# A vision tower's expert stage: the output bias goes from TensorE to GpSimd, and the last image's second layer goes in two banks

**Profiler page.** How to read it: one execution, slowest core, us unless ns; L and a number is a source line. 1 busy time by engine, 2 the same in 40 slices (tenths; PEclk the granted TensorE clock), 3 DMA queues, 4 the chain that set the end, 5 groups by cost and what they waited for, 6 DMA issues and landing times.

```text
span 540.0 us, 13327 instructions
## 1 busy us (share of the span) xinstructions
PE 501.9 (93%) x4530; PEld 419.4 (78%) x4530; DVE 385.4 (71%) x705; ACT 333.6 (62%) x519; POOL 322.1 (60%) x459
## 2 busy tenths in 40 slices
PE   7999778999999999999999989997888999999996
PEld 5687666787778777877787777775667989999996
DVE  5368544768668867877887677787668868778764
ACT  1350223476767677767776786666577767787772
POOL 4001323477687768677877767683476585776760
PEclk8799999999999999999999999999789999999999
DMA  8600034386765686758687855867113544444421
GB/s 246 212 2 0 0 56 63 70 129 120 118 123 117 105 130 109 114 103 134 110 124 135 136 103 97 130 134 195 39 60 138 192 143 157 146 167 174 153 83 39
DMA packets 75375, 62.17 MB, mean 115 GB/s; under 512 B 7312, under 2 KB 70848, under 8 KB 75328
## 3 DMA queue, kind: packets, MB, share of 16 engines
q1 hardware_dynamic: 74480, 61.37, 52.1%
q10 hardware_dynamic: 848, 0.19, 0.2%
HBM read 23.52 MB, written 4.19 MB: 51 GB/s over the span
## 4 chain that ended last, share of the span: by engine, by line
PE 77%; DVE 7%; ACT 6%; issue 4%; DVEq 2%; POOL 1%; SPq 1%; DMA 1%; ACTq 0%; POOLq 0%
PE PO L1441 8%; PE S L1418 5%; PE PM L1318 4%; PE PM L1522 4%; PE S L1391 4%; PE S L1318 4%; PE S L1319 4%; PE S L1320 4%; PE PM L1320 4%; PE PM L1319 4%; PE PO L1318 3%; PE S L1387 3%; PE PO L1319 3%; PE PO L1320 3%; PE PO L1351 3%
## 5 line engine op out<-in xcount | busy, mean ns | idle before, releaser
L493 POOL TENSOR_SCALAR_AFFINE_SELECT PT<-PT 128x512 f32<-128x512 f32 x128 | 78.4, 636 | 64.6 <-ACT PT L806 64.6
L806 ACT ACTIVATE PT<-S 128x1536 f32<-128x1536 f32 x64 | 92.7, 1448 | 9.1 <-PE S L1422 8.5
L1127 DVE TENSOR_REDUCE mx<-S 128x4 f32<-128x1024 f32 x64 | 76.7, 1198 | 27.6 <-PE S L1391 27.6
L1441 PE MATMUL PO<-PT,Va 128*32 128x256 f32 (+1 forms) x1024 | 55.9, 337 | 5.1 <-POOL PT L493 5.1
L451 POOL TENSOR_TENSOR QR<-QF,QB 128x512 f32<-128x512 f32 x32 | 37.0, 1157 | 34.9 <-ACT QB L763 34.4
L1103 DVE RECIPROCAL SC<-SC 128x256 f32<-128x256 f32 x32 | 55.6, 1736 | 0.1
L1441 PEld LDWEIGHTS PO<-PT,Va 128*32 128x32 f32 x1024 | 27.3, 110 | 27.3 <-issue 8.0
L1130 DVE TENSOR_REDUCE mx<-S 128x4 f32<-128x512 f32 x64 | 43.4, 678 | 5.8 <-PE S L1407 5.7
L784 ACT COPY OS<-PO 128x512 f32<-128x512 f32 x32 | 18.7, 586 | 40.6 <-PE PO L1441 40.6
L855 ACT ACTIVATE S<-S,farena 128x256 f32<-128x256 f32 x64 | 26.0, 445 | 27.4 <-PE S L1320 27.3
L1318 PE MATMUL PM<-xTH,w1H 128*128 128x256 f32 x128 | 38.9, 304 | 3.9 <-DVE xTL L1111 3.6
(11 more groups left out here) (207 smaller groups left out, 1512.9 us busy)
## 6 DMA issues: line engine op xcount, KB each, us to landing
QK<-QB SPq DMA_DIRECT2D x192, 128.0 KB, 3.9
farena<-in_wx SPq DMA_DIRECT2D x16, 515.0 KB, 4.0
farena<-in_wx SPq DMA_DIRECT2D x16, 512.0 KB, 3.7
hN<-in_x SPq DMA_DIRECT2D x8, 512.0 KB, 9.1
AU<-OS SPq DMA_DIRECT2D x32, 128.0 KB, 3.9
SC<-OS SPq DMA_DIRECT2D x32, 128.0 KB, 3.6
out_h<-fin SPq DMA_DIRECT2D x15, 256.0 KB, 2.1
QK<-mB SPq DMA_DIRECT2D x64, 4.0 KB
```

What stands on the lines that cost most here:

```text
L493: pool.affine_select(out=v, in_=v, compare_op=ALU.is_ge, fill=0.0, base=0, pattern=[[0, GH], [1, P]], channel_multiplier=-1).then_inc(s_se ...
L806: nc.scalar.activation(PT[:, g, :], S2[:, :], ACT.Exp, scale=float(D) ** -0.5).then_inc(s_exp, 1)
L1127: dve.tensor_reduce(m[:, 1, :], S1[:, 0:1024].rearrange("p (h q) -> p h q", h=GH), AX, ALU.max).then_inc(s_mx, 1)
L1441: ins = mm(dst, vb[:, kt, h, :, :].rearrange("p d c -> p (d c)"), pr, start=(kt == 0), stop=(kt == 1), skip_group_check=True)
```

**Timings so far.**

| | before |
|---|---|
| median of 3 runs | 540.66 us (540.22 to 544.34) |
| the profiled execution | 541.78 us, span 540.0 us |
| PE busy | 501.9 us (93%) |
| DVE / ACT / POOL busy | 385.4 / 333.6 / 322.1 us |

**Reference program.**

```python
h = hidden_states                       # (16, 256, 256), after LayerNorm
sel = argmax(softmax(gelu(h[:, -1] @ Wp1 + bp1) @ Wp2 + bp2))
g = gelu(h @ W1[sel] + b1[sel])         # 256 -> 512
reasoned = g @ W2[sel] + b2[sel]        # 512 -> 256
out = reasoned @ Wo + bo                # bo: 256 values, the output bias
result = x + (h + 0.3 * out)            # x: the block's input, residual
```

**Modification.** The two bias matmuls of each image go, with the tiles that fed them. VectorE now makes 0.3 x bias once, and GpSimd adds it to the residual of each image (`output_bias`, one tensor_tensor of 128 x 512 float32, placed between `deviation` and `split_1`); `ffn_fin` waits for that addition. At the end of attention the loads of two experts are issued one slot later, ScalarE's residual base and bias copy come after a slot instead of in its middle, VectorE's base of image 2 comes after the first two output steps, and ScalarE's router step comes between two halves of a gelu. For the last image the two halves of the second layer's output go to two PSUM banks and are handed on one by one, and the output product runs half by half.

```diff
@@ -182,9 +182,6 @@
         wo_sb = carve(CH * E)
         bo_b = carve(E)
         bo_s = carve(E)
-        bo_r = carve(P).bitcast(BF16)
-        bo_k = carve(P).bitcast(BF16)
-        ones_k = carve(P // 2).bitcast(BF16)
         fmean = carve(TT)
         fneg = [carve(TT) for _ in range(2)]
         fone = [carve(TT) for _ in range(2)]
@@ -294,6 +291,7 @@
         f_ge = sem("f_ge")
         f_gh = sem("f_gh")
         f_wo = sem("f_wo")
+        f_bo = sem("f_bo")
         f_u = sem("f_u")
         f_g = sem("f_g")
         f_d = sem("f_d")
@@ -526,11 +524,20 @@
                 pool.tensor_tensor(fneg[b], fmean, rstd[:, b, :], ALU.mult).then_inc(f_rstd, 1)
                 pool.tensor_scalar(fone[b], rstd[:, b, :], 1.0, None, ALU.add).then_inc(f_rstd, 1)
 
+            def output_bias(n):
+
+                need(pool, f_base, (n + 1) * TT)
+                pool.sem_inc(s_turn, 1)
+                h = hN[:, bass.ds(n * TT, TT), :]
+                pool.tensor_tensor(h, h, bo_s.rearrange("p (o e) -> p o e", o=1).to_broadcast([P, TT, E]),
+                                   ALU.add).then_inc(f_bo, 1)
+
             def ffn(n, b, m):
 
                 split_2(n + 1, 1 - b)
                 if not isinstance(n, int) or n + 3 < B:
                     deviation(n + 3, 1 - b)
+                output_bias(n + 1)
                 if not isinstance(n, int) or n + 2 < B:
                     split_1(n + 2, b)
 
@@ -551,8 +558,11 @@
             last_slot(slot, UNITS)
             normalise(UNITS + 1, B, UNITS + 1)
             split_2(1, 1)
+            pool.wait_ge(f_wo, 1)
+            output_bias(0)
             split_1(2, 0)
             deviation(3, 1)
+            output_bias(1)
             ffn(1, 1, 0)
             router(1, 1)
             for n in range(2, 4):
@@ -662,10 +672,9 @@
                 if u == 26:
                     sp.wait_ge(f_idr, 16)
                     load_1(0, 0, expert(0))
-                if u == 27:
+                if u == 28:
                     load_1(1, 1, expert(1))
                     load_2(0, 0, expert(0))
-                if u == 28:
                     load_2(1, 1, expert(1))
                 if u == 30:
                     load_1(2, 0, expert(2))
@@ -858,13 +867,15 @@
                     need(act, f_ge, n * 4 + 2 * (j + 1))
                     nc.scalar.copy(gH[b][:, half_], g_ps(b, half_)).then_inc(f_gh, 1)
 
-            def ffn(n, b, m):
+            def ffn(n, b, m, step=None):
 
                 ffn_xh(n + 1, 1 - b)
                 split_2(n + 1, 1 - b, m + b)
                 if not isinstance(n, int) or n + 2 < B:
                     ffn_xn(n + 2, b)
-                ffn_gelu(n + 1, 1 - b)
+                ffn_gelu(n + 1, 1 - b, (0,))
+                router(1, step)
+                ffn_gelu(n + 1, 1 - b, (1,))
                 if not isinstance(n, int) or n + 2 < B:
                     split_1(n + 2, b, m + 1)
                     biases(n + 2, b, m + 1)
@@ -876,9 +887,6 @@
                 if u == 29:
                     ffn_base(0, 0)
                     split_1(1, 1, 0)
-                if u == 30:
-                    ffn_base(1, 1)
-                    biases(0, 0, 0)
                 if u == 31:
                     split_2(0, 0, 0)
 
@@ -893,6 +901,9 @@
                     ffn_xn(1, 1)
                 if u == 29:
                     ffn_xh(1, 1)
+                if u == 30:
+                    ffn_base(1, 1)
+                    biases(0, 0, 0)
 
             prologue(act, synth, slot)
             def router(part_, step):
@@ -916,10 +927,8 @@
             ffn_gelu(2, 0)
             split_1(3, 1, 1)
             biases(3, 1, 1)
-            for n in range(2, 4):
-                ffn(n, n % 2, n // 2)
-                if n == 3:
-                    router(1, 3)
+            for n, step in ((2, None), (3, 3)):
+                ffn(n, n % 2, n // 2, step)
             images(act, ffn, B - 1, done=4)
 
         @block.vector
@@ -1200,7 +1209,7 @@
             def ffn_fin(n, b, m):
 
                 need(dve, f_y, n + 1)
-                need(dve, f_base, (n + 1) * TT)
+                need(dve, f_bo, n + 1)
                 need(dve, f_out[b], m * 16)
                 for tt in range(TT):
                     f = fin[b][:, tt * E:(tt + 1) * E]
@@ -1227,25 +1236,25 @@
 
             def last_image(n, b, m):
 
+                def parts(bank, c, t0, count):
+                    dve.tensor_scalar(rH[b][:, c * S + t0:c * S + t0 + count], bank[:, t0:t0 + count],
+                                      WB[b][:, FT + c:FT + c + 1], None, ALU.add)
+                    dve.drain()
+                    dve.scalar_tensor_tensor(out=rL[b][:, c * S + t0:c * S + t0 + count], in0=bank[:, t0:t0 + count],
+                                             scalar=WB[b][:, FT + c:FT + c + 1],
+                                             in1=rH[b][:, c * S + t0:c * S + t0 + count],
+                                             op0=ALU.add, op1=ALU.subtract).then_inc(f_r, 1)
+
+                need(dve, f_d, n + 1)
+                need(dve, f_y, n - 1)
+                parts(PO, 0, 0, S)
+                need(dve, f_d, n + 2)
                 for tt in range(TT):
-                    if tt == 0:
-                        need(dve, f_d, n + 1)
-                        need(dve, f_wb, n + 1)
-                        need(dve, f_y, n - 1)
-                    for c in range(CH):
-                        t0 = c * S + tt * P
-                        dve.tensor_scalar(rH[b][:, t0:t0 + P], PO[:, t0:t0 + P],
-                                          WB[b][:, FT + c:FT + c + 1], None, ALU.add)
-                    dve.drain()
-                    for c in range(CH):
-                        t0 = c * S + tt * P
-                        dve.scalar_tensor_tensor(out=rL[b][:, t0:t0 + P], in0=PO[:, t0:t0 + P],
-                                                 scalar=WB[b][:, FT + c:FT + c + 1], in1=rH[b][:, t0:t0 + P],
-                                                 op0=ALU.add, op1=ALU.subtract).then_inc(f_r, 1)
+                    parts(PM, 1, tt * P, P)
                 need(dve, f_out[b], m * 16)
                 for tt in range(TT):
                     need(dve, f_y, n + 1 + tt)
-                    need(dve, f_base, (n + 1) * TT)
+                    need(dve, f_bo, n + 1)
                     dve.scalar_tensor_tensor(out=fin[b][:, tt * E:(tt + 1) * E],
                                              in0=y_ps(b ^ tt)[:, tt * E:(tt + 1) * E], scalar=0.3, in1=h_row(n, tt),
                                              op0=ALU.mult, op1=ALU.add).then_inc(f_fin, 1)
@@ -1270,19 +1279,10 @@
 
             def output_parts():
 
-                dve.memset(ones_k, 1.0)
-                dve.memset(bo_k, 0.0)
-                dve.tensor_copy(bo_r, bo_b)
                 dve.tensor_copy(woH, wo_sb)
+                dve.tensor_scalar(bo_s, bo_b, 0.3, None, ALU.mult)
                 dve.drain()
-                dve.tensor_copy(bo_k[0:1, :], bo_r[0:1, :])
-                tt_(bo_s, bo_b, bo_r, ALU.subtract)
-                tt_(woL, wo_sb, woH, ALU.subtract)
-                dve.drain()
-                dve.tensor_copy(bo_r, bo_s)
-                dve.drain()
-                dve.tensor_copy(bo_k[32:33, :], bo_r[32:33, :])
-                tt_(bo_k[64:65, :], bo_s[64:65, :], bo_r[64:65, :], ALU.subtract).then_inc(f_wo, 1)
+                tt_(woL, wo_sb, woH, ALU.subtract).then_inc(f_wo, 1)
 
             slots(dve, slot, router, after)
             last_slot(slot, UNITS - 1)
@@ -1292,12 +1292,12 @@
             inverse(UNITS + 1, B, UNITS + 1)
             ffn_xt(2, 0)
             ffn_rl(0, 0)
-            need(dve, f_base, 2 * TT)
-            ffn_base(2, 0)
             ffn_gl(1, 1)
             join(B - 1)
             ffn_fin(0, 0, 0)
             ffn_rl(1, 1)
+            need(dve, f_base, 2 * TT)
+            ffn_base(2, 0)
             ffn_base(3, 1)
             ffn_in(4, 0)
             ffn_gl(2, 0)
@@ -1592,7 +1592,7 @@
                     if f % 2:
                         ins.then_inc(f_u, 1)
 
-            def ffn_down(n, b):
+            def ffn_down(n, b, banks=(PO[:, 0:S], PO[:, S:2 * S])):
                 need(pe, f_l2, n + 1)
                 need(pe, f_r, n * CH)
                 for c in range(CH):
@@ -1600,35 +1600,36 @@
                         if c == 0 and f % 2 == 0:
                             need(pe, f_g, n * 2 + (f // 2 + 1))
                         w0 = CH * FF + f * E + c * P
-                        ins = three(PO[:, c * S:(c + 1) * S], (wH[b], wL[b]), (gH[b], gL[b]),
+                        ins = three(banks[c], (wH[b], wL[b]), (gH[b], gL[b]),
                                     lambda w: w[:, w0:w0 + P], lambda g_: g_[:, f * S:(f + 1) * S],
                                     start=(f == 0), stop=(f == FT - 1))
-                ins.then_inc(f_d, 1)
+                    if c == CH - 1 or isinstance(n, int) and n == B - 1:
```

(25 more changed lines are left out.)

**Effect.** The kernel now needs 2.0% more time.

| | before | after |
|---|---|---|
| median | 540.44 us (540.09 to 544.34, 4 runs) | 551.45 us (550.87 to 552.49, 4 runs) |
| ratio | | 1.0195, 95% interval 1.0159 to 1.0231 |
| span of the profiled execution | 540.0 us | 549.4 us |
| PE / DVE / ACT / POOL busy | 501.9 / 385.4 / 333.6 / 322.1 us | 502.9 / 395.3 / 333.8 / 342.2 us |

The change makes the kernel 11 us slower. First the slices and the chain of the page of after; they answer to those of the page before.

What follows compares the result with a forecast made beforehand. The prediction took TensorE to bound the expert stage, with a chain through GpSimd's `split_1` close behind. It summed 540.7 + 5.5 (addition) - 1.5 (last image) - 2 (end of attention) = 542.7, called 542.5 us, range 536 to 547.

Steps and rivals of the forecast that it cites:

- What bounds the kernel: Expert stage: TensorE's matmuls nearly back to back, about 8.2 us an image; chain through GpSimd's `split_1` close behind, about 8.1 us.
- Half of its lengthening reaches each image: Expert stage: chain through `split_1` spans two first layers, so (1.16 - 0.24) / 2, about +0.45 us an image, +5.5 us.
- The addition's duration: GpSimd's 128x512 addition in front of `split_1`: 1.16 us, as the same shape took in attention.
- The last image: Kernel's end: first half handed on early, three matmuls instead of six with their bias, about 1.5 us less.
- The end of attention: Reordering takes 1.1 us of ScalarE and about 1.5 us of VectorE from a stretch where TensorE idles: -2 us.
- The strongest rival: GpSimd's addition takes 2.3 us beside VectorE, adding another 7 us, near 549.5 us; slower by over 1% given 0.18.
- The range: Whole kernel: 536 to 547 us, likeliest 542.5; faster by over 1% 0.14, within 1% 0.68, slower by over 1% 0.18.

Runs made afterwards that it cites:

- The bias part alone: Kernel before with the two bias matmuls of each image out and GpSimd's addition in front of `split_1`: 555.57 us against 543.48 us beside it, ratio 1.0254.
- the rest alone: Kernel after with the bias matmuls and their tiles back and no GpSimd addition: 535.94 us against 543.48 us for the kernel before, ratio 0.9874.

**Why the prediction was wrong.**

The main cause of the measured outcome: GpSimd's addition of the output bias, 1.30 us an image (1.26 us until the next operation starts), stretches a closed circle of GpSimd and VectorE from about 7.8 us, which TensorE's 8.05 us had hidden, to 9.06 us, and this becomes the pace. An image took 9.04 us instead of 8.05, and the kernel 551.45 us instead of 540.44. With the addition left out the kernel took 535.9 us.

- **What bounds the kernel.** It said that TensorE bounds the expert stage, with GpSimd's `split_1` close behind. Right: TensorE already waited 0.26 us in front of every second first layer, and GpSimd's circle had 0.2 to 0.3 us of slack an image, which the change overran. Its "about 8.2 us" for an image was 8.05.
- **"Half of its lengthening reaches each image", +0.45 us an image and +5.5 us in all. This is the step that failed.** It saw a chain that starts when TensorE ends a second layer and ends at a first layer two images later. That chain exists: with both the addition and the matmuls left out, the 0.24 us less of TensorE's work gave 0.12 us an image. But GpSimd has a circle of its own that does not pass through TensorE: `split_2`, VectorE's residual base and statistics, `deviation`, the addition, `split_1`, and `split_2` again. All that is added to a circle beyond its slack counts in full. The trace before showed the link: VectorE's base of image n+2 took 0.72 us alone but 1.18 us beside `split_2`, and ended 0.47 us behind its end. This base does not get past `split_2`, and `deviation` waits for the statistics behind the base. Measured over twelve images: +11.5 us, and +3.5 us more from image 1 to 2, where TensorE waited 2.25 us for VectorE, whose bases had met `split_2` (11.32 us from image 1 to 2; 7.98 with the addition left out). Three runs separate the two mechanisms. With the addition moved behind `split_1`, where the chain would no longer feel it, the kernel still took 548.8 us. With another GpSimd operation of 1.04 us an image the kernel took 564.5 us, and GpSimd's settled round grew by 0.84 us, where half would be 0.50 and the whole 1.00; the missing 0.16 us are 0.32 us less of waiting in every second round. With VectorE's statistics put in front of its held base it took 544.5 us: there the held base is out of the circle and the chain that the prediction had priced is the limit. That this is near the 542.5 us forecast is in part luck, since the same swap also takes the base's 0.64 us out of the chain; from image 6 to 14 an image took 8.32 us (+0.26, and not the +0.45 of the sum).
- **The addition's duration**, 1.16 us by the same shape in attention: measured 1.28 to 1.33 us. A small error.
- **The last image**, -1.5 us: -1.4 us from VectorE's first operation behind the last second layer to the end of the span (6.2 to 4.7). Right.
- **The end of attention**, -2 us, called the least certain term: 2.3 us less in the profile after and 2.7 us less where only the reordering was applied, but 1.5 us less with the addition left out, moved behind `split_1` or joined by a second one, and 0.3 us more with the statistics before the base. Right in direction; the size is one that scatters. The bias part alone cost 2.5% (1.6 to 3.4), the rest alone gained 1.3% (0.7 to 1.9).
- **The strongest rival**, an addition that takes 2.3 us beside VectorE, near 549.5 us: near the time, but not by its mechanism. The addition stays at 1.3 us; that its number came near is luck. It is VectorE's base that is held by another GpSimd operation, and that operation is older than the change.
- **The range**, 536 to 547 us, missed by 4.5 us, and 18% for slower by over 1% was too little: a bound that has just been passed deserved its own search for circles.

Not separated by a run: images 2 to 6 of the kernel after took 9.83 us each rather than 9.04. Most of this is older than the change, as they took 8.67 us rather than 8.05 in the kernel before. TensorE's mean granted clock was 0.83 to 0.87 in the windows of 10 us from 420, 430 and 450 us, which hold idle times of 2.25, 1.62 and 1.90 us, and 1.00 in the one from 470 us with 1.74 us. With the statistics before the base an idle time of 2.19 us stands in the window from 420 us, and its clock was 1.00. Whether that adds to the time or only fills the wait for GpSimd is open.

**What to carry to other kernels.**

Before work is moved to an engine that looks idle (GpSimd was busy 60% of the span, though 76% from 490 to 520 us), add up its own round: its operations, plus every wait on an engine that itself waits for it. If that sum is within a few tenths of the pace, all that is added beyond these tenths counts in full (here 1.0 of 1.3 us), and moving it within the round leaves the pace as it is (9.06 us in both places). Waits between the same two operations that are alike to a hundredth in every round (1.73 us here; before the change only in every second) are a sign of such a circle, and the first thing to try is another order on the engine that is waited for: here, the statistics ahead of the held base.

**What the runs showed of the hardware.**

- VectorE's tensor_scalar from SBUF to SBUF (128x256 float32, twice) takes 0.72 us alone. Beside a GpSimd tensor_tensor that runs when it starts, the first ends 0.15 us and the second 0.47 to 0.48 us behind the end of that operation: 1.70 us in all beside one of 2.00 us, 2.16 us beside one of 2.39 us. With a second GpSimd operation in each round the two met two GpSimd operations in every second round: the first ended 0.15 us behind the one, the second 0.15 to 0.16 us behind the other. The profile counts the hold as busy time of VectorE. The hold also goes the other way: with the statistics before the base, GpSimd's first small operation of `deviation` met the base in every second round and took 0.38 us instead of 0.21. The statistics (bn_stats, 128x256, twice) took 0.74 us beside the same GpSimd operation, no longer than alone. The Trainium skill, SBUF — State Buffer, "SBUF: two separate sides", describes the lock of the shared ports as one for operations in a two-port mode or with two SBUF inputs; VectorE: DVE Perf Modes, "Mode 2×_2P", counts a float32 tensor_scalar with source and destination in SBUF among the operations that use both ports. The held one agrees with the two pages.
- GpSimd's own 128x512 addition stayed at 1.28 to 1.33 us in all its sixteen uses; one with both inputs broadcast from 256 values took 1.04 us.
- TensorE's granted clock was 1.00 from 490 to 520 us of the kernel after, with idle times of 1.24 us an image; from 420 to 430 us, with one of 2.25 us, the mean was 0.83, so about a third of that window lay at 1.2 GHz and the rest at 2.4 GHz (an estimate from the mean of the two levels). With the statistics before the base the same window held an idle time of 2.19 us and its mean was 1.00.
